# An audio tower with experts: transfers moved to other queues, gates merged, fewer early experts, and new step orders

**Profile.** How to read it: one execution, slowest core, us unless ns; L and a number is a source line. 1 busy time by engine, 2 the same in 40 slices (tenths; PEclk the granted TensorE clock), 3 DMA queues, 4 the chain that set the end, 5 groups by cost and what they waited for, 6 DMA issues and landing times.

```text
span 172.5 us, 4076 instructions
## 1 busy us (share of the span) xinstructions
PE 153.0 (89%) x1532; PEld 85.3 (49%) x1532; DVE 103.6 (60%) x413; ACT 89.1 (52%) x145; POOL 29.2 (17%) x49
## 2 busy tenths in 40 slices
PE   6979999978899989999599999999999949999700
PEld 5755855667555444444344345455544423555300
DVE  0513159598995988317969755968952277631251
ACT  0346796766584547642327544564566526566210
POOL 8990012060033300000330000303000003000030
PEclk9999999999999999999879999999999999999985
DMA  3345492400037900067920228880023599200002
GB/s 105 103 104 169 125 186 58 109 2 0 4 104 206 244 8 0 27 175 223 262 56 0 54 70 211 221 227 8 4 58 80 162 232 243 61 0 4 0 0 45
DMA packets 15112, 17.02 MB, mean 99 GB/s; under 512 B 8174, under 2 KB 11287, under 8 KB 15029
## 3 DMA queue, kind: packets, MB, share of 16 engines
q1 hardware_dynamic: 13789, 16.15, 36.2%
q10 hardware_dynamic: 856, 0.46, 0.9%
q0 software_dynamic: 448, 0.15, 0.6%
HBM read 15.27 MB, written 0.97 MB: 94 GB/s over the span
## 4 chain that ended last, share of the span: by engine, by line
PE 49%; issue 14%; DMA 12%; DVE 8%; SPq 6%; ACT 3%; ACTq 2%; POOL 2%; POOLq 1%; DVEq 0%
PE z L1057 12%; PE y L1071 12%; DMA gate_all<-gates_dram 7%; SPq L379 5%; DMA filt_pad<-filt_row 3%; PE z L936 2%; PE a L987 2%; PE z L1033 2%; PE z L945 2%; PE a L973 2%; DMA gates_dram<-gates_t 2%; PE a L1018 2%; PE z L957 2%; PE a L997 2%; DVE h L755 1%
## 5 line engine op out<-in xcount | busy, mean ns | idle before, releaser
L532 ACT ACTIVATE hid<-z 128x750 f32<-128x750 f32 x64 | 50.6, 797 | 39.9 <-PE z L1057 35.8
L1057 PE MATMUL z<-xg,w_s 64*64 64x375 f32 x512 | 58.2, 481 | 0.3 <-ACT hid L532 0.3
L1071 PE MATMUL y<-hid,w_s 64*64 64x375 f32 x512 | 57.5, 486 | 0.0
L846 DVE TENSOR_TENSOR xg<-xa_t,gate_all 128x375 f32<-128x375 f32 x60 | 32.3, 548 | 26.6 <-PE z L1057 13.6
L1071 PEld LDWEIGHTS y<-hid,w_s 64*64 64x64 f32 x512 | 21.6, 135 | 19.1 <-issue 15.9
L1057 PEld LDWEIGHTS z<-xg,w_s 64*64 64x64 f32 x512 | 21.0, 132 | 19.6 <-issue 15.2
L587 POOL TENSOR_TENSOR stat_A<-stat_A,minus_half 125x6 f32<-125x6 f32 x4 | 6.3, 1563 | 55.7 <-DVE stat_A L760 55.7
L587 POOL TENSOR_TENSOR stat_F<-stat_F,minus_half 125x6 f32<-125x6 f32 x4 | 5.3, 1321 | 57.1 <-DVE stat_F L647 57.1
L593 POOL TENSOR_TENSOR stat_t<-stat_t,minus_half 125x6 f32<-125x6 f32 x4 | 6.0, 1488 | 24.5 <-DVE stat_t L727 24.5
L1033 PE MATMUL z<-centring,y_t 128*125 128x128 f32 x24 | 4.1, 314 | 5.3 <-DVE y_t L799 5.3
L799 DVE TENSOR_REDUCE y_t<-y 128x375 f32<-128x750 f32 x4 | 3.7, 935 | 6.4 <-PE y L1071 6.4
(11 more groups left out here) (174 smaller groups left out, 197.5 us busy)
## 6 DMA issues: line engine op xcount, KB each, us to landing
gate_all<-gates_dram SPq DMA_DIRECT2D x54, 187.5 KB, 4.0
x_in<-in_x_dram SPq DMA_DIRECT2D x6, 187.5 KB
gate_all<-gates_dram SPq DMA_DIRECT2D x12, 93.8 KB, 2.9
out_dram<-y_out SPq DMA_DIRECT2D x7, 93.8 KB
w_s<-in_L_ffn_w_dram SPq DMA_DIRECT2D x1, 512.0 KB, 8.7
w_s<-w_s SPq DMA_DIRECT2D x4, 128.0 KB, 3.0
w_s<-in_L_ffn_w_dram SPq DMA_DIRECT2D x1, 504.0 KB
w_last<-last_row SPq DMA_DIRECT2D x1, 504.0 KB
```

Of the source, the lines that this page charges most:

```text
L532: act.activation(hid[:, n % HID], z_pair[e % 2][:, :, 0:TO], ACT.Relu).then_inc(hid_ready.sem, 1)
L846: nc.vector.tensor_tensor(xg[:, n % XG], xa_t[g % 2][:], gate_all[:, e], ALU.mult).then_inc(xg_ready.sem, 1)
L1057: ins = mm(z[e % 2][b][q, 0:TO], w1_s[f, e, q], xg[f, n % XG], start=True, stop=True)
L1071: ins = mm(y[h][b * D:(b + 1) * D, 0:TO], w2_s[q, e, :], hid[q, (E * g + e) % HID, b], start=e == 0, stop=e == E - 1)
```

**Starting point.**

| what | value |
|---|---|
| time, median of 3 runs (lowest to highest) | 173.97 us (173.68 to 174.01) |
| the profiled execution: its own time, its span | 174.54 us, 172.5 us |
| TensorE (PE) busy | 153.0 us, 89% of the span |
| VectorE (DVE) busy | 103.6 us, 60% |
| ScalarE (ACT) busy | 89.1 us, 52% |
| mean granted clock of TensorE | 0.973 of full |
| chain that ended last: PE, issue, DMA | 49%, 14%, 12% |

**Reference program.**

```python
# token part: x (8, 750, 64) -> h (8, 375, 64)
out = tanh(tanh(x @ W_in[0] + b_in[0]) @ W_in[1] + b_in[1])
out = abs(core_diag) * out * out
out = tanh(tanh(out @ W_out[1] + b_out[1]) @ W_out[0] + b_out[0])
h = conv(out, conv_filter)            # 15 taps, stride 2, the same for each feature

# attention, no softmax
xn = layernorm(h)
a = relu(where(causal, (xn @ Wq.T) @ (xn @ Wk.T).T, 0)) / max(row, 1)
h = h + (a @ (xn @ Wv.T)) @ Wo.T

# 16 experts, computed densely; the two best gates of a token weigh them
xn = layernorm(h)
vals, idx = top_k(xn @ gate_w + gate_b, 2);  w = softmax(vals)
expert_out[e] = relu(xn @ w1[e] + b1[e]) @ w2[e] + b2[e]
y = xn + sum(w[k] * expert_out[idx[k]] for k in (0, 1))
h = h + layernorm(y) * gamma + beta
```

**Patch.**

- The filter's three stores to DRAM and the load of the band move from ScalarE's queue to SyncE's; the second sequence's x of groups 1 to 3 moves from SyncE's queue to ScalarE's.
- The three stores of the turned gates become one transfer, and the two broadcast loads of each gate chunk (one for each sequence of the group) become one of twice the size. So do the two of `gate_rows`, which come two chunks later.
- w1 is loaded as eight experts on each half of the partitions. The correction runs over both halves in two VectorE passes and not four, and the copies go both ways between the halves, so the product indexes w1 by `(e + HALF * b) % E`.
- Two experts of group 0 are early ones, not four. GpSimd has one memset more (`w1_last`).
- The orders in which the engines walk the steps are new.

```diff
-ROWS_AT = 4
-XE = 4
+ROWS_AT = 6
+XE = 2
+HALF = 8
...
-        w1_last = sb("w1_last", [DX, E, F])
+        w1_last = sb("w1_last", [P, HALF, F])
-        b2_s = sb("b2_s", [P, D])
-        gate_rows = sb("gate_rows", [P, 2, TO])
+        b2_s = sb("b2_s", [D, PAIR, D])
+        gate_rows = sb("gate_rows", [D, 2, TO])
...
             "tensor": """
-                T0.0 S0.8 W0.3 T0.1 W0.3 T0.2 S0.1 T1.0 S0.2 T0.3 T1.1 S0.7 T0.4 T1.2 T0.5 T2.0 T3.0 A0.1 T0.6 T1.3
-                T2.1 A0.2 T1.4 A0.3 T2.2 T3.1 A0.4 T1.5 A0.5 T3.2 T1.6 T2.3 T3.3 T2.4 T3.4 A0.8 A1.1 A0.9 T2.5 T3.5
-                T2.6 T3.6 A0.12 E0.0 A1.2 in0.0 E0.1 A1.3 E0.2 in0.1 E0.3 A1.4 in0.2 out0.0 A1.5 in0.3 out0.1 in0.4
...
+                T0.0 S0.8 W0.3 T0.1 S0.1 W0.2 S0.2 T0.2 S0.7 T0.3 T1.0 T0.4 T2.0 T0.5 T1.1 T0.6 A0.1 T3.0 A0.2 T2.1
+                T1.2 A0.3 T2.2 A0.4 T3.1 A0.5 T1.3 T2.3 T3.2 T1.4 T2.4 A0.8 T3.3 A0.9 T1.5 T3.4 T1.6 A1.1 A0.12
+                T2.5 A1.2 T3.5 A1.3 T2.6 T3.6 A1.4 E0.0 E0.1 A1.5 in0.0 in0.1 in0.2 out0.0 out0.1 in0.3 out0.2
...
             "vector": """
...
-                gate2.11 gate2.12 gate2.13 gate2.14 gate2.15 gate3.0 gate3.1 gate3.2 gate3.3 gate3.4 F2.0 gate3.5
-                F2.2 F2.4 F2.3 gate3.6 gate3.7 gate3.8 F2.6 gate3.9 gate3.10 gate3.11 gate3.12 gate3.13 gate3.14
...
+                H3.0 gate2.13 gate2.14 gate2.15 gate3.0 F1.4 gate3.1 gate3.2 F2.0 gate3.3 F2.2 F1.6 gate3.4 gate3.5
+                gate3.6 gate3.7 F2.4 gate3.8 gate3.9 gate3.10 gate3.11 gate3.12 F2.3 F2.6 gate3.13 gate3.14
...
         # SyncE, stage A step 12
-                    rows = gates_dram[g].rearrange("b e (r p) -> r b e p", r=NR)
-                    for r in range(NR):
-                        sp.dma_start(rows[r], gates_t[r * PAIR * E:(r + 1) * PAIR * E, :]).then_inc(gates_out.sem, 16)
-                    sp.wait_ge(gates_out.sem, gates_out.after(g, NR))
+                    sp.dma_start(bass.AP(gates_dram, g * PAIR * E * TO, [[TOK, NR], [TO, PAIR * E], [1, TOK]]),
+                                 gates_t[:]).then_inc(gates_out.sem, 16)
+                    sp.wait_ge(gates_out.sem, gates_out.after(g, 1))
...
-                        for b in range(PAIR):
-                            sp.dma_start(gate_all[b * D:(b + 1) * D, e0:e1, :],
-                                         gates_dram[g, b, e0:e1].partition_broadcast(D))\
-                                .then_inc(gate_all_ready[k].sem, 16)
+                        src = bass.AP(gates_dram, (g * PAIR * E + e0) * TO, [[E * TO, PAIR], [0, D], [1, (e1 - e0) * TO]])
+                        sp.dma_start(gate_all[:, e0:e1, :].rearrange("p e t -> p (e t)"), src)\
+                            .then_inc(gate_all_ready[k].sem, 16)
...
         # SyncE, start
             load_x(sp, 0, 0, (0, SPLIT, TOK))
+            sp.dma_start(filt_pad[0:1, MID:MID + TAPS], filt.unsqueeze(0)).then_inc(ld_filt, 16)
+            sp.wait_ge(filt_zero, 1)
+            sp.dma_start(filt_pad[0:1, 0:MID], filt_row[:, 0:MID]).then_inc(ld_filt, 16)
+            sp.dma_start(filt_pad[0:1, MID + TAPS:ROW], filt_row[:, 0:ROW - MID - TAPS]).then_inc(ld_filt, 16)
             sp.wait_ge(zeroed, 1)
             for b in range(PAIR):
                 sp.dma_start(w_tok[b * D:(b + 1) * D, 0:2, b * D:(b + 1) * D],
                              w_in.rearrange("n d m -> d n m")).then_inc(ld_in, 16)
-            for b in range(PAIR):
-                load_x(sp, 1, b)
+            load_x(sp, 1, 0)
+            sp.wait_ge(ld_filt, 48)
+            shifts = bass.AP(filt_pad, 0, [[1, TOK], [1, BANDW]])
+            sp.dma_start(band[:, 0:BANDW], shifts).then_inc(ld_band, 16)
...
         # ScalarE, start
+            load_x(act, 1, 1)
             act.wait_ge(warm, 1)
             act.activation(scratch[:, 1:2], scratch[:, 0:1], ACT.Tanh).then_inc(warm, 1)
-            act.dma_start(filt_pad[0:1, MID:MID + TAPS], filt.unsqueeze(0)).then_inc(ld_filt, 16)
-            act.wait_ge(filt_zero, 1)
-            act.dma_start(filt_pad[0:1, 0:MID], filt_row[:, 0:MID]).then_inc(ld_filt, 16)
-            act.dma_start(filt_pad[0:1, MID + TAPS:ROW], filt_row[:, 0:ROW - MID - TAPS]).then_inc(ld_filt, 16)
+            for g in (2, 3):
+                load_x(act, g, 1)
...
-                elif s == 3:
                     act.dma_start(bias_last[:, 0, :], b_out[0].partition_broadcast(TOK)).then_inc(ld_bias, 16)
-                    act.wait_ge(ld_filt, 48)
-                    shifts = bass.AP(filt_pad, 0, [[1, TOK], [1, BANDW]])
-                    act.dma_start(band[:, 0:BANDW], shifts).then_inc(ld_band, 16)
...
         # VectorE
-                    nc.vector.tensor_tensor(w1_s[0:DX, es], w1_s[0:DX, es], w1_last[:, es], ALU.subtract).then_inc(w1_ready, 1)
+                    nc.vector.tensor_tensor(w1_s[0:P - 1, es], w1_s[0:P - 1, es], w1_last[0:P - 1, es], ALU.subtract).then_inc(w1_ready, 1)
...
         # TensorE
-                        ins = mm(z[e % 2][b][q, 0:TO], w1_s[f, e, q], xg[f, n % XG], start=True, stop=True)
+                        ins = mm(z[e % 2][b][q, 0:TO], w1_s[f, (e + HALF * b) % E, q], xg[f, n % XG], start=True, stop=True)
```

More of the change, by code:

```diff
@@ L211, in audio_tower @@
         ld_b1 = sem("ld_b1")
+        last_blank = sem("last_blank")
         ld_row = sem("ld_row")
@@ L272, in audio_tower @@
         gates_t_ready = signal("gates_t_ready")
-        gates_out = signal("gates_out", NR, 16)
-        gate_all_ready = [signal(f"gate_all_ready{k}", PAIR, 16) for k in range(len(CHUNKS))]
-        gate_rows_in = signal("gate_rows_in", PAIR, 16)
+        gates_out = signal("gates_out", 1, 16)
+        gate_all_ready = [signal(f"gate_all_ready{k}", 1, 16) for k in range(len(CHUNKS))]
+        gate_rows_in = signal("gate_rows_in", 1, 16)
         b2_added = signal("b2_added")
@@ L295, in audio_tower @@
             "tensor": """
-                T0.0 S0.8 W0.3 T0.1 W0.3 T0.2 S0.1 T1.0 S0.2 T0.3 T1.1 S0.7 T0.4 T1.2 T0.5 T2.0 T3.0 A0.1 T0.6 T1.3
-                T2.1 A0.2 T1.4 A0.3 T2.2 T3.1 A0.4 T1.5 A0.5 T3.2 T1.6 T2.3 T3.3 T2.4 T3.4 A0.8 A1.1 A0.9 T2.5 T3.5
-                T2.6 T3.6 A0.12 E0.0 A1.2 in0.0 E0.1 A1.3 E0.2 in0.1 E0.3 A1.4 in0.2 out0.0 A1.5 in0.3 out0.1 in0.4
-                out0.2 in0.5 out0.3 b0.0 in0.6 out0.4 A1.8 in0.7 out0.5 A1.9 A2.1 in0.8 out0.6 in0.9 out0.7 in0.10
-                out0.8 A1.12 in0.11 A2.2 out0.9 in0.12 A2.3 out0.10 in0.13 A2.4 out0.11 in0.14 A2.5 out0.12 in0.15
@@ L301, in audio_tower @@
[L301 to L305, removed]
@@ L306, in audio_tower @@
-                out2.11 in2.14 out2.12 in2.15 out2.13 out2.14 in3.0 out2.15 in3.1 F2.1 out3.0 out3.1 in3.2 in3.3
-                in3.4 out3.2 in3.5 out3.3 in3.6 b3.0 out3.4 in3.7 out3.5 in3.8 out3.6 in3.9 out3.7 in3.10 out3.8
-                in3.11 out3.9 in3.12 out3.10 in3.13 out3.11 in3.14 out3.12 in3.15 out3.13 out3.14 out3.15 F3.1""",
-            "scalar": """
[L310 to L317, removed]
@@ L318, in audio_tower @@
-            "vector": """
[L319 to L325, removed]
-                gate2.11 gate2.12 gate2.13 gate2.14 gate2.15 gate3.0 gate3.1 gate3.2 gate3.3 gate3.4 F2.0 gate3.5
-                F2.2 F2.4 F2.3 gate3.6 gate3.7 gate3.8 F2.6 gate3.9 gate3.10 gate3.11 gate3.12 gate3.13 gate3.14
+                T0.0 S0.8 W0.3 T0.1 S0.1 W0.2 S0.2 T0.2 S0.7 T0.3 T1.0 T0.4 T2.0 T0.5 T1.1 T0.6 A0.1 T3.0 A0.2 T2.1
@@ new lines, in audio_tower @@
+                T1.2 A0.3 T2.2 A0.4 T3.1 A0.5 T1.3 T2.3 T3.2 T1.4 T2.4 A0.8 T3.3 A0.9 T1.5 T3.4 T1.6 A1.1 A0.12
+                T2.5 A1.2 T3.5 A1.3 T2.6 T3.6 A1.4 E0.0 E0.1 A1.5 in0.0 in0.1 in0.2 out0.0 out0.1 in0.3 out0.2
+                in0.4 A1.8 in0.5 out0.3 A1.9 A2.1 in0.6 out0.4 in0.7 out0.5 out0.6 in0.8 A1.12 out0.7 A2.2 in0.9
+                in0.10 A2.3 out0.8 b0.0 in0.11 A2.4 out0.9 in0.12 A2.5 out0.10 in0.13 in0.14 out0.11 out0.12 in0.15
+                out0.13 out0.14 out0.15 in1.0 in1.1 A2.8 F0.1 A3.1 A2.9 in1.2 in1.3 out1.0 out1.1 out1.2 in1.4
@@ new lines, in audio_tower @@
+                out1.3 in1.5 in1.6 out1.4 A2.12 out1.5 in1.7 A3.2 out1.6 in1.8 in1.9 A3.3 out1.7 out1.8 in1.10 A3.4
+                b1.0 in1.11 A3.5 out1.9 in1.12 out1.10 in1.13 out1.11 in1.14 out1.12 in1.15 out1.13 out1.14 in2.0
+                out1.15 A3.8 in2.1 F1.1 A3.9 out2.0 in2.2 in2.3 out2.1 in2.4 out2.2 in2.5 out2.3 in2.6 out2.4 in2.7
+                out2.5 A3.12 in2.8 in2.9 out2.6 out2.7 in2.10 out2.8 in2.11 b2.0 out2.9 in2.12 out2.10 in2.13
+                out2.11 in2.14 in2.15 out2.12 out2.13 out2.14 out2.15 in3.0 in3.1 F2.1 out3.0 in3.2 in3.3 out3.1
@@ new lines, in audio_tower @@
+                in3.4 out3.2 in3.5 out3.3 in3.6 out3.4 in3.7 out3.5 in3.8 out3.6 in3.9 out3.7 in3.10 out3.8 b3.0
+                in3.11 in3.12 out3.9 out3.10 in3.13 out3.11 in3.14 out3.12 in3.15 out3.13 out3.14 out3.15 F3.1""",
+            "scalar": """
+                S0.0 T0.1 T0.2 T0.3 T1.0 T0.4 T0.5 T2.0 T0.6 A0.1 T1.1 A0.2 T2.1 T3.0 A0.3 T1.2 A0.4 T2.2 T3.1 T1.3
```

(78 more changed lines are left out.)

**Estimate beforehand.** The prediction took TensorE to bound the kernel, 153.0 of 172.5 us busy. Its sum was 173.97 - 1.0 (start) - 1.1 (early experts) - 2.0 (stage F holes) = 169.9 us, range 167.0 to 173.2.

**Outcome.** Run time went up by 87.9%.

The changed kernel takes 327.04 us (median of 10 runs, 326.17 to 328.22). The kernel before took 174.21 us in the same rounds, so the ratio is 1.879, with an interval of 1.873 to 1.885.

The account below looks back on a forecast made before the run.

Parts of the forecast that it names:

- The step that failed: Gate transfers before stage F's centring product: half as many issues, at 0.6 us each, counted towards about 2.0 us given back.
- strongest way to the other side: Merged gate transfers land later, some 1.4 us four times, ending near 175.5 us; slower by over 0.2% had chance 0.12.
- The holes before stage F's centring product: Three TensorE holes, 5.3 us: fewer gate issues and y_t's reduction two experts earlier on VectorE give back about 2.0 us.
- Two early experts fewer: Two early experts, not four, take two turns of three transposes off TensorE, about 1.1 us; no new gate wait expected.
- The start: TensorE's 1.5 us hole before the first tanh: moving transfers from ScalarE to SyncE frees ScalarE and gains 1.0 us.
- The three filter issues ahead of the first weights: Price at the start: first weights wait behind them some 1.6 us, at 0.43 to 0.81 us each; part was slack.

**Why the prediction missed by 157 us.**

The forecast was 169.9 us, faster; the kernel took 327.0 us.

**The main cause: the merged gate load is served by two DMA engines.** The two loads of a gate chunk, one for each sequence, became one whose source has the dimensions 2 x 64 x run of elements. With that load alone split again, by sequence, so that 64 is the outermost count, the kernel took 168.95 us against 172.49 us of the kernel before. With the merged load alone put into the kernel before, it took 317.47 us. It isn't the size: two loads of 187.5 KB, each for one expert and still 2 outermost, took 338.47 us. And the rate follows the outermost count: with 2 the loads move about 52 GB/s at a DMA share of 0.13 to 0.14 (2.1 to 2.2 of sixteen engines), with 4 it is 102 GB/s at a share of 0.26 (4.2 engines). With 64 it is 233 GB/s at a share of 0.94 from 50 to 61 us, and 246 GB/s at 0.98 from 130 to 138 us. The packets of the traces say the same: with a count of 2 exactly two were under way for 87% of the time from 241 to 295 us, with 4 four for 72% of the time from 100 to 120 us, and with 64 sixteen or more for 73% of the time from 50 to 61 us.

The Trainium skill states this rule, in "DMA: Bandwidth & Descriptors", section "Why a DMA increments its semaphore by 16 and not by 1": a transfer goes to the largest number of engines up to 16 that divides the slowest dimension, other than 1, of both access patterns. By that rule the merged load gets 2 engines, the one with four rows 4, and the split ones 16. The shares of 0.13, 0.26 and 0.94 of sixteen agree.

What it costs: the 62 experts whose gates are loaded take 192,000 bytes each, 11.9 MB in all. At 51 GB/s that is 233 us, more than the whole kernel took before. The chain of waits in the changed kernel is made of it:

```profile
DMA 59%; SPq 20%; PE 8%; issue 7%; DVE 3%; POOLq 0%; POOL 0%; ACT 0%; DVEq 0%; ACTq 0%
DMA gate_all<-gates_dram 48%; SPq L379 11%; DMA gates_dram<-gates_t 9%; SPq L350 5%; DMA w_tok<-in_L_tok_W_out_dram 3%; SPq L372 2%; PE z L945 1%; PE z L954 1%; DVE xg L855 1%; PE a L954 1%; PE z L920 1%; DVE y_out L827 1%; PE a L996 1%; PE y L945 0%; PE z L966 0%
```

The share of "SPq", the queue on which SyncE issues, and of the gates' own store is part of the same cause: issues of 0.6 us became issues of up to 8.3 us, and a small store behind them reached DRAM late.

**The step that failed.** The prediction took it that half as many issues move the same bytes at the same rate, and so only counted the issue time saved. It priced the transfer by bytes and by issues and didn't look at its shape; a change of the rate was no term of its sum, and no reason was given. Its strongest way to the other side did name the merged transfer landing late, but put it at 1.4 us four times; the wait was 159.2 us of VectorE. The numbers to see it stood in the diff (the source's first dimension is `[E * TO, PAIR]`, a count of 2) and in the profile of the kernel before. There 66 loads, each for one sequence, drove the engines to a share of 0.9 and the rate to 262 GB/s in the fullest slices, so a fall of the rate to a quarter could not be hidden:

```profile
DMA  3345492400037900067920228880023599200002
GB/s 105 103 104 169 125 186 58 109 2 0 4 104 206 244 8 0 27 175 223 262 56 0 54 70 211 221 227 8 4 58 80 162 232 243 61 0 4 0 0 45
```

**TensorE's clock fell as a result.** Its mean granted clock went from 0.973 to 0.754: between waits TensorE did little, and in such stretches the rows show 0.72 to 0.79 as the mean of its two levels, 1.2 and 2.4 GHz. The product of an expert with w1 took 677 ns as a mean, against 481 ns before. With the gate loads split again the mean was back at 0.984 and that product at 479 ns. TensorE's busy time rose by 53 us, but its idle time by 100 us, and both are gone with the load.

**The holes before stage F's centring product, forecast to shrink by 2.0 us of 5.3.** With the load split again TensorE waited there 1.2 us for VectorE and 0.3 us for ScalarE. So they shrank by 3.8 us, and the term of 2.0 us was half of what it is. Of the two reasons given, half as many issues and an earlier place of the reduction in VectorE's order, the first is not needed for the loads: in this kernel there are 68 issues of `gate_all` loads, against 66 before. How much of it comes from the orders and how much from other parts wasn't tried.

**Two early experts fewer, forecast 1.1 us.** With the load split, six transposes in place of twelve were on TensorE, 0.9 us busy and not 2.1, and no wait at the first gated expert replaced them: VectorE waited 3.1 us for gates in the whole kernel, and 12.6 us before. The step holds there; in the changed kernel itself the first gated expert waited 6.7 us.

**The start, forecast to gain 1.0 us, lost time on TensorE.** These times are of the kernel with the gate loads split again; in the changed kernel they are within 0.2 us of them, but for the first wait. ScalarE's first tanh did start earlier, at 9.62 us against 10.44 us, 0.8 us of the 1.0 us. The three filter issues ahead of the first weights took 1.64 us together, as priced (they had been 0.81, 0.43 and 0.36 us, and not 0.43 to 0.81 us each), but little of it was slack: the first product came at 8.65 us against 7.43 us. And the third product of the first stage started at 16.97 us against 13.50 us. Three things are in the rows: W_in landed late and left TensorE without work for 1.1 us before its first product (2.1 us in the changed kernel); W_out, queued behind x and the band, ended a wait of VectorE's at 15.89 us; and the four products that lay the bias, moved ahead, took 2.92 us where they had taken 1.55 us. Issuing W_out earlier moved the third product only to 16.28 us and the kernel not at all (168.17 us beside 168.38 us). So W_out's lateness alone is not what the start pays for, as long as the bias products stand where they stand. One of those took 839 ns against 481 ns before. In the changed kernel the granted clock was 0.50, so 1.2 GHz, from 10 to 18 us:

```profile
8.00:10.00 2.00, 1.33 (x16) 0.79 (x16) 0.81 (x2) 0.36 (x1) 1.92 (x5) 0.62 0.42 144
10.00:18.00 8.00, 7.17 (x49) 4.33 (x49) 2.67 (x12) 1.94 (x4) 3.81 (x8) 0.50 0.52 146
18.00:24.00 6.00, 6.00 (x45) 5.47 (x39) 0.00 (x0) 2.97 (x5) 0.00 (x0) 0.66 0.70 169
```

With the gate loads split again a bias product took the same 839 ns, but the same column reads 1.00, so at the start the durations say more of the clock than the column does:

```profile
10.00:18.00 8.00, 7.33 (x53) 4.39 (x49) 2.67 (x12) 1.99 (x5) 3.81 (x8) 1.00 0.57 137
```

Before, the products of this stage had fallen from 0.91 to 0.55 us for eight by 11.06 us; now the same eight still take 0.90 us at 16.97 us. Six transposes of x took 1.51 us at 18.43 us and 0.81 us at 22.04 us, so the lower level lasted some 11 us longer. What TensorE did before that differs in the wait for W_in and in the order of the filling products. The changed kernel's own trace points at the wait: six transposes took 0.94 us at 5.64 us, then TensorE waited 2.1 us for W_in, and the clock was at its lower level behind it. In the kernel before and in the one with the loads split the same six took 1.65 us, so there the clock was low by then; it had risen by 11 us in the first, which had no wait for W_in, and only by 22 us in the second, which waited 1.1 us. No run of the new order had W_in early, so this isn't shown.

**The sum.** The rest of the change, without the merged load, was worth 3.5 us in one comparison (168.95 us against 172.49 us, ratio 0.979, 0.973 to 0.985) and 6.2 us in another (168.38 us against 174.58 us, ratio 0.964, 0.954 to 0.973), where the sum had 4.1 us. That the two are near each other is in part luck, since the terms are off in both directions: the holes gave 1.8 us more than forecast, and at the start TensorE's products ran slow for longer. The profiles fit that: TensorE's idle time fell from 19.5 to 14.2 us, while its busy time stayed, 153.0 and 152.9 us, although there were six transposes fewer. What the start alone costs at the end wasn't measured.

**What to carry to other kernels.**

When two transfers are merged into one, read the outermost count of both of its sides before its bytes: a new dimension of 2 in front can take fourteen of sixteen DMA engines away, and the issue time saved (0.6 us here) is nothing beside it. In a profile the sign is a low and even DMA share, near a small number over sixteen, together with long waits for that very transfer. If a broadcast to both partition halves is to be one transfer, its outermost count has to be large: 64 ran at the full rate here, and 2 and 4 did not. One load for each half was the better form here.

**What the runs showed of the hardware.**

- The rate by outermost count, for loads of gates from DRAM: 52 GB/s with 2, 102 GB/s with 4, and 233 to 246 GB/s with 64. A packet of 3,000 bytes took 0.12 us as a median with two or four packets under way, and 0.19 us with sixteen, so about 25 GB/s for each engine in the first two cases and about 15 in the last.
- A queue with slow transfers on it holds up its issuer. SyncE's issues of gate loads took 0.60 us as a median in the fast form (most: 1.50 us) and 4.43 us in the slow one (most: 8.34 us), and what stood behind them, a load of 46.9 KB, took 18.7 to 19.4 us from issue to landing.
- Twice the rate took away two thirds of the loss: 327.0 us at 52 GB/s, 222.7 us at 102 GB/s, 169.0 us with the loads split. The 104 us gained are near the 116 us by which 11.9 MB come sooner at 102 GB/s than at 51. At 102 GB/s TensorE still waited 24.6 us for gated inputs, since the gates of a group exist only late and are then wanted at once.
